# Two of 28 gathered columns picked by one-hot products in two more passes of a graph network kernel

**Profiler page.** The page is one execution under the profiler, slowest core; times in us unless marked ns, Lnnn a source line. Parts: engine busy times, 40 slices in busy tenths (PEclk is TensorE's granted clock), DMA queues, the critical chain, the costliest instruction groups (busy, mean ns, idle before and its releaser), DMA issues. The chain is left out here.

```text
span 11508.1 us, 72976 instructions
## 1 busy us (share of the span) xinstructions
PE 5247.7 (46%) x16702; PEld 3273.6 (28%) x16702; DVE 6984.1 (61%) x10718; ACT 2925.0 (25%) x3561; POOL 8573.2 (74%) x8284
## 2 busy tenths in 40 slices
PE   5434338875785787678578610002111422242222
PEld 5434324332333333333233210001111322232222
DVE  6333336664664666466466645554555589858987
ACT  1001011111212111221211122222333355435543
POOL 7888877776776777777677677767777677767775
PEclk7555558886897888789688855555555555555555
DMA  5333332221221222122133333333333344434442
GB/s 182 36 33 37 33 61 61 69 68 45 70 66 50 63 69 65 47 70 66 51 114 112 99 102 115 115 106 94 118 118 116 111 152 146 153 107 152 146 153 90
DMA packets 589977, 1052.82 MB, mean 91 GB/s; under 512 B 307752, under 2 KB 372352, under 8 KB 578640
## 3 DMA queue, kind: packets, MB, share of 16 engines
q0 software_dynamic: 377664, 397.96, 16.8%
q1 hardware_dynamic: 160398, 343.55, 8.8%
q10 hardware_dynamic: 51842, 310.55, 6.9%
HBM read 634.21 MB, written 430.09 MB: 92 GB/s over the span
## 5 line engine op out<-in xcount | busy, mean ns | idle before, releaser
L845 POOL DMA_INDIRECT turned<-d_t,idx x6496 | 6326.8, 974 | 1979.4 <-issue 1979.4
L950 PE MATMUL banks<-proj,wide 128*128 128x462 f32 x7840 | 3386.9, 595 | 915.6 <-DVE wide L1039 877.5
L950 PEld LDWEIGHTS banks<-proj,wide 128*128 128x128 f32 x7840 | 1603.2, 207 | 2696.5 <-issue 2576.4
L1105 DVE COPY idx<-src 128x28 int32 x252 | 46.5, 185 | 2383.1 <-DMA turned<-d_t,idx 2373.6
L983 PE MATMUL banks<-ident,wide 128*128 128x128 f32 x994 | 283.8, 433 | 2562.7 <-ACT wide L865 1259.0
L640 POOL DMA_INDIRECT d_acc<-work,idx x784 | 1238.9, 1580 | 250.7 <-issue 236.2
L1188 DVE TENSOR_TENSOR_SCAN wide<-banks,wide 128x224 f32<-128x224 f32 (+1 forms) x1008 | 1023.7, 1076 | 6.5 <-DVE wide L1182 0.8
L913 ACT ACTIVATE banks<-factors 128x28 f32<-128x28 f32 (+1 forms) x252 | 55.7, 221 | 3755.1 <-DVE factors L1161 3755.1
L983 PEld LDWEIGHTS banks<-ident,wide 128*128 128x128 f32 x994 | 188.2, 230 | 2635.1 <-ACT wide L865 1315.8
L1172 DVE TENSOR_TENSOR wide<-turned,banks 128x1792 f32<-128x1792 f32 x252 | 847.1, 3361 | 0.0
L927 ACT COPY wide<-wide 128x924 f32<-128x924 f32 (+1 forms) x252 | 470.5, 1867 | 1111.9 <-DVE wide L1188 1111.9
(11 more groups left out here) (291 smaller groups left out, 7869.6 us busy)
## 6 DMA issues: line engine op xcount, KB each, us to landing
d_e<-wide ACTq DMA_DIRECT2D x168, 924.0 KB
turned<-d_t,idx POOLq DMA_INDIRECT x6496
d_e<-wide ACTq DMA_DIRECT2D x84, 1008.0 KB
wide<-d_b SPq DMA_DIRECT2D x60, 1344.0 KB
wide<-d_b SPq DMA_DIRECT2D x60, 896.0 KB, 4.5
wide<-d_edge SPq DMA_DIRECT2D x86, 448.0 KB, 7.1
d_b<-wide SPq DMA_DIRECT2D x28, 1344.0 KB, 6.5
wide<-d_key SPq DMA_DIRECT2D x145, 256.0 KB, 3.3
```

Source lines behind the costliest of these rows:

```text
L845: gp.indirect_dma_start(rows[:, b, k, :], None, table[:, :], offset(idx[:, b, k:k + 1])).then_inc(s["gathered"][b], 16)
L950: mm = nc.tensor.matmul(ps_cols[i], hot[:, place, i, j, :], flat(g.proj[:, j * SET:(j + 1) * SET, :]), start=j == 0, stop=j == SETS - 1)
```

**Timings so far.**

| what | before |
| --- | --- |
| time, median of 3 | 11537.47 us (11533.66 to 11538.02) |
| profiled execution | 11510.3 us, span 11508.1 us |
| PE busy | 5247.7 us (46%) |
| VectorE (DVE) busy | 6984.1 us (61%) |
| ScalarE (ACT) busy | 2925.0 us (25%) |
| GpSimd (POOL) busy | 8573.2 us (74%) |
| gathers of source rows (line 845) | 6496, 6326.8 us busy, 1979.4 us between them ("issue") |

**Computes.**

```python
# dot network (x: 6250 x 64; src, dst: 100000 edges)
q, k, f = feat @ Wq + bq, feat @ Wk + bk, feat @ Wf + bf
e = leaky_relu(jnp.sum(k[src] * q[dst], axis=-1), 0.2)
a = segment_softmax(e, dst)
out = segment_sum(f[src] * a[:, None], dst)
# multi-head network, layer i of 3 (4 heads of 16)
scores = einsum('ehd,ehd->eh', q[dst], k[src]) / 4 + e @ We[i]
alpha = segment_softmax(scores, dst)
agg = segment_sum(alpha[:, :, None] * v[src], dst)
h = layernorm(h + agg @ Wo[i]) * gn[i] + bn[i]
e = layernorm(e + gelu(concat([h[src], h[dst], e]) @ Wem[i] + bem[i])) * ge[i] + be[i]
```

**Change tried.** TensorE picks 2 of 28 columns in the dot pass and in the first multi-head pass too. There the sets hold 4 tiles (13 sets, the last of one tile), since a tile's row is 128 wide and 4 x 128 fill one PSUM bank; one buffer of one-hots instead of two. The node phase's result stays in SBUF as the table, 192 words a tile, of which the products read the first 128. The chunk's destination rows, `b_rows`, are loaded into the remaining 64 words of each of its first 28 tiles; before they had a contiguous buffer. A second set of keys (row within the set of 4) is made in the start phase and stored in HBM. In the multi-head pass the products come behind the chunk's edge products in TensorE's program. The later multi-head passes (`update`) still gather 28 columns, and the graph-attention passes are left as they were, but for the order of their 7 sets.

```diff
-COLS = {"gat": 4}
-PICKED = max(COLS.values())
-AHEAD = 0
-SETS = 7
+COLS = {"gat": 4, "dot": 2, "multi": 2}
+SET_OF = {"gat": 7, "dot": 4, "multi": 4}
+AHEAD_OF = {"gat": 0, "dot": 0, "multi": 0}
+HOT_BUFS = {"gat": 2, "dot": 1, "multi": 1}
+PICKS = {SET_OF[kind]: (COLS[kind], AHEAD_OF[kind] + CHUNKS) for kind in COLS}
...
-    X = COLS.get(kind, 0)
+    X, SET = 0 if update else COLS[kind], SET_OF[kind]
+    SETS = -(-C // SET)
...
+    if X and kind != "gat":
+        kept = node_tiles("gat", out_w=3 * D)[1]
+        table = kept.pop("out")
+        tiles.update(before_table=[P, words(kept) - words(tiles)], kept_table=table)
+    else:
+        tiles.update(b_rows=[P, K, BW])
...
+    b_rows = tiles["b_rows"] if "b_rows" in tiles else tiles["kept_table"][:, 0:K, TW:TW + BW]
...
     @block.tensor
     def _(pe):
+        sets = [0, SETS - 1, *range(1, SETS - 1)]
+
         def columns(n, place, first=False):
 
             for i in range(X):
                 if not first:
                     pe.wait_ge(s["cols_taken"], X * (n - 2) + i + 1)
                 pe.wait_ge(s["hot_made"], X * (n - 1) + i + 1)
-                for j in range(SETS):
-                    mm = nc.tensor.matmul(ps_cols[i], hot[:, place, i, j, :],
-                                          flat(g.proj[:, j * SET:(j + 1) * SET, :]),
-                                          start=j == 0, stop=j == SETS - 1)
+                for j in sets:
+                    c0, c1 = j * SET, min(j * SET + SET, C)
+                    mm = nc.tensor.matmul(ps_cols[i][:, 0:(c1 - c0) * TW], hot[:, place % HOTS, i, j, :],
+                                          table_sb[:, c0:c1, 0:TW], start=j == 0, stop=j == sets[-1])
                 mm.then_inc(s["cols_done"], 1)
...
+            mm.then_inc(s["we_product"], 1)
+            if update:
+                old_product(chunk + 1, 1 - b, t + b)
+            if X and (more or b == 0):
+                columns(chunk + 2, b)
+
+        pairs(pe, one)
...
-            one_hots(1, 1)
-            one_hots(0, 1)
+            for n in range(1, HOTS + 1):
+                one_hots(n, n % 2, 1)
...
             if X and more:
-                one_hots(b, t + 2 + AHEAD // 2 + b)
+                n = b + AHEAD + 2 + HOTS
+                one_hots(n, n % 2, t + (n + 1) // 2)
```

More of the change, by code:

```diff
@@ L208, in start @@
         later["b_rows"] = ph.sbuf("b_rows", [P, 2, K, D])[:]
+        g.key = ph.sbuf("key", [P, KT])
+        g.before, g.after = ph.sbuf("before", [P, P]), ph.sbuf("after", [P, P])
         banks = ph.psum("banks", [P, 8, 512])[:]
@@ L237, in prepare @@
     bnd = ph.sbuf("bnd", [P, 8])
[L238 to L242, removed]
+    widest, longest = max(k for k, _ in PICKS.values()), max(n for _, n in PICKS.values())
+    set_i = ph.sbuf("set_i", [P, longest, widest], I32)
+    set_f = ph.sbuf("set_f", [P, longest, widest])
+    picked = ph.sbuf("picked", [P, 2, longest, widest])
+    set_row = {n: ph.sbuf(f"set_row{n}", [P, steps + 1, k]) for n, (k, steps) in PICKS.items()}
+    turned_keys = {n: ph.sbuf(f"turned_keys{n}", [(steps + 1) * k, P]) for n, (k, steps) in PICKS.items()}
     gat_wT = ph.sbuf("gat_wT", [D, D + 2 * D])
@@ L245, in prepare @@
     ps_hist, ps_cum, ps_tot, ps_w = (banks[:, i] for i in range(2, 6))
-    ps_turn = ps_cum[0:(STEPS + 1) * PICKED, 128:256]
+    ps_turn = {n: ps_cum[0:(steps + 1) * k, (i + 1) * P:(i + 2) * P] for i, (n, (k, steps)) in enumerate(PICKS.items())}
     block = ph.now
@@ L261, in _ @@
         sp.wait_ge(s["loaded"], 16 * LOADS)
-        sp.wait_ge(s["keys_set"], 2)
-        sp.dma_start(g.d_key.rearrange("(r p) -> r p", p=P), turned_keys[:]).then_inc(s["keys_stored"], 16)
-        sp.wait_ge(s["keys_stored"], 16)
+        for i, n in enumerate(PICKS):
+            sp.wait_ge(s["keys_set"], len(PICKS) + i + 1)
+            sp.dma_start(g.d_key[n].rearrange("(r p) -> r p", p=P), turned_keys[n][:]).then_inc(s["keys_stored"], 16)
+        sp.wait_ge(s["keys_stored"], 16 * len(PICKS))
     @block.scalar
@@ L375, in _ @@
         link(nc.vector.memset(g.src[:, KT:], 0))
[L376 to L389, removed]
+        for n, (cols, steps) in PICKS.items():
+            ahead = steps - CHUNKS
+            high, low, whole, part = (x[:, 0:steps, 0:cols] for x in (picked[:, 0], picked[:, 1], set_i, set_f))
+            link(nc.vector.memset(set_row[n][:, steps:, :], 0.0))
+            for one, ids in ((high, hi_f), (low, lo_f)):
+                if ahead:
+                    nc.vector.tensor_copy(one[:, 0:ahead], ids[:, K - cols * (ahead + 1):K - cols].rearrange(
+                        "p (c k) -> p c k", k=cols))
+                link(nc.vector.tensor_copy(one[:, ahead:], ids.rearrange("p (c k) -> p c k", k=K)[:, :, K - cols:]))
+            if n == 7:
+                link(nc.vector.tensor_scalar(whole, high, 37.0 / P, None, ALU.mult))
+                link(nc.vector.tensor_scalar(whole, whole, 8, None, ALU.logical_shift_right))
+                link(nc.vector.tensor_scalar(part, whole, float(n), None, ALU.mult))
+            else:
+                link(nc.vector.tensor_scalar(whole, high, 1.0 / P, None, ALU.mult))
+                link(nc.vector.tensor_scalar(whole, whole, 64 - n, None, ALU.bitwise_and))
+                link(nc.vector.tensor_copy(part, whole))
+            link(nc.vector.scalar_tensor_tensor(g.in_set[n][:], high, 1.0 / P, part, ALU.mult, ALU.subtract))
+            nc.vector.tensor_tensor(set_row[n][:, 0:steps, :], part, low, ALU.add).then_inc(s["keys_set"], 1)
+            v.wait_ge(s["keys_set"], list(PICKS).index(n) + 1)
@@ L390, in _ @@
+        for i, n in enumerate(PICKS):
+            v.wait_ge(s["keys_turned"], i + 1)
+            nc.vector.tensor_copy(turned_keys[n][:], ps_turn[n]).then_inc(s["keys_set"], 1)
         table_row(g.dst0[:], dst_i[:, 1:2], lo_i[:, 0:1], lo_f[:, 0:1], hi_f[:, 0:1])
@@ L434, in _ @@
         nc.tensor.matmul(ps_tot[:, 0:C], g.ones[:], sums[:, 0], start=True, stop=True).then_inc(s["pe_done"], 1)
-        pe.wait_ge(s["keys_set"], 1)
-        nc.tensor.transpose(ps_turn, flat(set_row[:]), g.ident[:]).then_inc(s["keys_turned"], 1)
+        for i, n in enumerate(PICKS):
+            pe.wait_ge(s["keys_set"], len(PICKS) + i if i else 1)
+            nc.tensor.transpose(ps_turn[n], flat(set_row[n][:]), g.ident[:]).then_inc(s["keys_turned"], 1)
         pe.wait_ge(s["loaded"], 16 * LOADS)
@@ L650 @@
 GROUPS = [(j * GC, (j + 1) * GC) for j in range(NG)]
-COLS = {"gat": 4}
-PICKED = max(COLS.values())
-AHEAD = 0
-STEPS = AHEAD + CHUNKS
-SETS = 7
-SET = C // SETS
-assert SETS * SET == C
+COLS = {"gat": 4, "dot": 2, "multi": 2}
[3 more added lines that the diff above has]
+PICKS = {SET_OF[kind]: (COLS[kind], AHEAD_OF[kind] + CHUNKS) for kind in COLS}
 def edge_tiles(kind, update=False, clear=None, **_):
-    X = COLS.get(kind, 0)
+    X, SET = 0 if update else COLS[kind], SET_OF[kind]
+    SETS = -(-C // SET)
     H = NH if kind == "multi" else 1
@@ L667, in edge_tiles @@
     EW = DE if kind == "multi" else 1
[L668 to L671, removed]
+    R2 = [P, 2, R, K], [P, 2, K, R]
+    b_f, prod, e_T = [P, 2, BW, K], [P, K, D if kind != "gat" else 1], [P, K // 4 if kind == "multi" else 1, P]
+    tiles = dict(values=R2[0], b_f=b_f) if kind == "dot" else dict(values=R2[0], prod=prod, e_T=e_T)
+    if X and kind != "gat":
+        kept = node_tiles("gat", out_w=3 * D)[1]
+        table = kept.pop("out")
+        tiles.update(before_table=[P, words(kept) - words(tiles)], kept_table=table)
+    else:
+        tiles.update(b_rows=[P, K, BW])
+    tiles.update({"b_f": b_f} if kind != "dot" else {"e_T": e_T})
+    tiles.update(state=R2[1], e_rows=[P, 2, K, EW],
+                 pre=[P, K, EW if update else 1], sq=[P, K, EW if update else 1],
+                 zeros=[P, K, 96] if clear is not None else [P, 1, 1])
     if X:
-        tiles.update(hot=[P, 2, X, SETS, P], keys=[P, 2, X, P], found=[P, X, SET, TW])
+        tiles.update(hot=[P, HOT_BUFS[kind], X, SETS, P], found=[P, X, SET, TW if kind == "gat" else 1])
+        if kind != "dot":
+            tiles["keys"] = [P, 2, X, P]
     return dict(rows=[P, 2, K, TW]), tiles
@@ L725, in edges @@
     LINES = [(k, k + K // 4) for k in range(0, K, K // 4)]
-    X = COLS.get(kind, 0)
-    KG = K - X
+    X, SET = 0 if update else COLS[kind], SET_OF[kind]
+    SETS = -(-C // SET)
+    KG, AHEAD, HOTS = K - X, AHEAD_OF[kind], HOT_BUFS[kind]
     s = ph.signals("pool_steps sp_steps we_read state_init dve_link logits_done exps_done loaded e_turned e_copied "
@@ L734, in edges @@
     rows = rows["rows"]
-    b_rows, b_f, values, state, prod, e_rows, e_T, pre, sq, zeros = (
-        tiles[n] for n in "b_rows b_f values state prod e_rows e_T pre sq zeros".split())
+    b_f, values, state, e_rows, e_T, pre, sq, zeros = (
+        tiles[n] for n in "b_f values state e_rows e_T pre sq zeros".split())
+    free = flat(g.proj[:]) if kind == "dot" else None
```

(74 more changed lines are left out.)

**Estimate beforehand.** GpSimd's gathers were taken to bound both changed passes: 2.5 us off each of 28 chunks in two passes, 140 us, less 10 us for side costs, gave 11408 us, range 11385 to 11465.

**Outcome.** Faster: a run takes 1.2% less time than it did.

| what | before | after |
| --- | --- | --- |
| time, median of 6 | 11535.57 us (11528.33 to 11538.02) | 11398.85 us (11390.33 to 11400.81) |
| ratio | | 0.9881, 95% interval 0.9868 to 0.9894 |
| profiled execution | 11510.3 us, span 11508.1 us | 11374.63 us, span 11372.8 us |
| PE busy | 5247.7 us | 6551.4 us |
| VectorE busy | 6984.1 us | 7387.8 us |

The kernel is 137 us faster, 1.2%. The page of after: instruction groups (busy us, mean ns of one, idle before), then the issue of the destination-row loads (us to landing).

The account below looks back on a forecast made before the run.

Parts of the forecast that it names:

- the gathers set the pace: Dot and multi-head passes: GpSimd issues gathers with no wait, 1.30 us each, 36.4 and 36.1 us a chunk of 28.
- the undisturbed cost of a gather: Both changed passes: 0.94 us plus 0.30 us of issue, so 2 fewer gathers take 2.5 us off each chunk.
- VectorE's added work: Each chunk: one-hots, products, a sum and a small mask take 7.5 us against 15.6 us idle.
- 23 us a chunk at a mixed clock: TensorE's picked products, 24 of 512 columns and two of 128; 28 us open in dot pass, about 25 in multi-head.
- strongest way to the other side: TensorE stays at low clock, about 47 us a chunk with the pick, giving about 12130 us; chance of slower 0.04.
- The picks don't slow the gathers: From the graph-attention passes, which have more of this work: gathers there still cost 1.24 us.
- Some 10 us were taken off: Deduction from the gain for late multi-head chunks, strided destination-row loads, the first columns and the second key table.
- late chunks in the multi-head pass: Picked products queue behind the edge products, about 25 us open; a late chunk could cost some tenths of a us.
- The sum before that: Gain before the deduction: 2.5 us a chunk over 28 chunks and two passes, 140 us.

**Why the prediction was right.**

Predicted were 11408 us, within 11385 to 11465, and measured 11398.85. The main cause of the 137 us gained: in both passes GpSimd issues gathers without a pause, at 0.944 + 0.305 us each, and whatever else a chunk needs fits beside them. The change leaves out 112 of them, 112 x 1.25 = 140 us. Four runs show it. With 26 gathers a chunk and no picks at all the kernel takes 0.9874 of the time before, with the picks it takes 0.9881; with the picks made but all 28 columns gathered it takes 1.0015. Picks in the dot pass alone give 0.9940, in the multi-head pass alone 0.9936.

Point by point:

- That the gathers set the pace was read from their idle time, which is all "issue" before (93.9 us for 308) and after (92.9 us for 305), while VectorE stood waiting for rows 15.6 us in a chunk of the multi-head pass before. It holds.
- The sum took the undisturbed cost of a gather, 1.24 to 1.25 us, and not the mean of the pass, 1.30 us. That was right, since the holding is per chunk: the four products of gathered rows with destination rows hold a chunk's gathers by some 1.2 us, with 28 gathers a chunk (35.1 and 31.5 us held in the two passes) as with 26 and no picks (32.6 and 31.0). The measured time alone, a gain of 122 to 152 us by the interval, can't tell 140 from 112 x 1.30 = 146 us.
- VectorE's added work was put at 7.5 us a chunk and is 7.2 (one-hots 1.88 us each for 2.0, products 0.69 for 0.6, sum 1.89 for 2.0). It has 7.6 us of idle left in a chunk of the dot pass and 5.4 in the multi-head pass.
- TensorE was put at 23 us a chunk at a mixed clock. Its products of the two passes are busy 1316.3 us in 56 chunks, 23.5 us, and in the dot pass it is idle another 10.8 us a chunk. The prediction's strongest way to the other side, that the engine idle until then stays at its low clock, didn't come: the granted clock, 0.50 of full speed in both passes before, which is 1.2 GHz, is 0.81 and 0.84 in them after, that is mostly at 2.4 GHz.
- "The picks don't slow the gathers" is the step that doesn't quite hold, if only by some us. It was taken from the graph-attention passes, where no gather is held at all: 3360 gathers are 3170.7 us busy, 0.944 each. But these passes have no product of two large SBUF operands, the one kind of instruction that holds a gather in the dot and multi-head passes, where every gather over 1.2 us overlaps it. Over all profiled runs but the one that changed the products' operand, a pass with picks has 30 to 51 us held, that is beyond 0.944 us a gather (mean of six 39), a pass without 29 to 38 us (mean of eight 33), and the picks with all 28 columns gathered took 1.0015 of the time before (1.0005 to 1.0025). What differs is how often one gather is held to the end of all four products, 3.5 us for 0.94, instead of two for a shorter time: 13, 1, 10, 7, 6 and 3 times in the passes with picks, 2, 0, 2, 1, 5, 0, 0 and 4 times in those without. The changed kernel's profile has the 13 in the dot pass where the one before has 2, which is its 15 us less gain.
- Some 10 us were taken off for late chunks in the multi-head pass, the strided loads, the first columns and the second key table. The sum before that came to 140 us and the change gives 137, and none of these reasons showed: the kernel before with strided loads alone takes 1.0000 of its time (within 11 us), the dot pass's gathers begin 2.2 us earlier than before, so the second key table isn't seen, and VectorE's masking doesn't wait for the products (1.6 us in 26 in the multi-head pass). The runs show the holding above in their place, some 6 us a pass on the mean. That the forecast came within 9 us is partly luck: in the profile the two passes give 125 us, and an unchanged pass, 9 us shorter, adds to it.

What stays open is why picks make the long holds likelier. It is not only where a gather starts: over seven profiled runs, of the gathers that start 0.90 to 1.14 us after the first of the four products, 38 of 104 are held over 3 us in passes with picks and 14 of 187 in passes without (a window chosen after looking at the timelines). No run separated this from the products' own small slow-down (984 ns for 964).

**What to carry to other kernels.**

Where an engine issues without a pause, count what leaves its stream at the undisturbed cost, and look for the holds that are per chunk separately: they stay. Give the work to engines that wait for that stream in every chunk, and check that each new term fits in that wait; here 7 us of VectorE and 23 us of TensorE a chunk cost 0.07% of the kernel's time by one comparison (26 gathers a chunk with and without picks) and 0.15% by another (28 gathers with all that the change adds, and without). Before taking a neighbouring stage as proof that two engines don't disturb each other, check that it has the same kinds of operands.

**What the runs showed of the hardware that was not expected.**

An indirect gather that GpSimd issues is held while VectorE runs tensor-tensor products whose operands both lie in SBUF: over four products of 0.96 to 0.98 us, 0.94 us becomes mostly 1.4 to 1.8 us for one or two gathers, or 3.5 us for one. With the second operand in PSUM the four products, now 0.62 us each, hold nothing (longest gather 0.985 and 1.057 us), and the kernel goes from 0.9881 to 0.9811 of the time before, 80 us from two of its passes, where 81 us had been held. The Trainium skill, page "GPSIMD Engine Reference", section "Specifications", says that GpSimd's SBUF interfaces are shared with VectorE, with contention for VectorE instructions with two SBUF inputs; this case agrees, and adds that the issue of a gather suffers from it, with the sizes above. One-hots of 1664 elements, 1.88 us each with one operand in PSUM, sums of 1.89 us with a single input, and scans of 1.07 us with one operand in PSUM don't hold a gather while they run: none of the 86 gathers over 1.2 us in the two passes after overlaps one of them by more than 0.3 us, while some 150 undisturbed ones overlap the one-hots by over 0.5 us.
